# Routing stage of a one-core vision block: a softplus in two column parts, the shared expert's first clips behind both, and slot numbers computed ahead of the slot tables

## The chip, the cores and the metric

The kernel runs on one core of one Trainium2 chip. The metric is the device time of one execution in microseconds (us). Before the change it was 1161.28 us, the median of three runs (1160.69 to 1163.78).

## What is computed

The reference builds token rows with a state space kernel, puts a class token in front, adds causal attention over layer-normalized rows, and then adds a mixture of experts. Only the last part is touched. For its 2056 token rows it reads:

```python
logits = flat @ router_w.T                            # 32 experts
scores = jnp.sqrt(jax.nn.softplus(logits))
_, idx = jax.lax.top_k(scores + expert_bias, K)       # K = 4
topv = jnp.take_along_axis(scores, idx, axis=1)
topv = topv / (topv.sum(axis=-1, keepdims=True) + 1e-20)
out = sum over experts of p[:, e] * swiglu(flat, gate_w[e], up_w[e], down_w[e])
out = out + swiglu(flat, shared_gate_w, shared_up_w, shared_down_w)
```

where swiglu clips the gate and the up product to -7..7 and multiplies silu(gate) by up before the down product. A shared expert sees every row.

## The kernel before, in words

The kernel is a chain of blocks: the state space stage, attention, routing (`route_stage`, line 1110 on) and the expert stage (`expert_stage`). Each block ends with a barrier of all engines, so the expert stage begins only when the last engine has finished routing.

`route_stage` holds the tokens in 17 tiles of 128 rows (NT = 17, the last one nearly empty), in groups of four tiles (GROUPS, five groups: tiles 0 to 3, 4 to 7, 8 to 11, 12 to 15, and 16). Every engine has its own program, written out by hand in a fixed order, and the engines meet at semaphores.

- The start. TensorE (PE) transposes rows, makes logits and transposes them back, group by group. ScalarE (ACT) copies each group's logits into `L` (line 1359) and counts `lt_taken` up. L is 128 partitions by 17 x 32 = 544 columns.
- VectorE (DVE) waits for all five groups (line 1480) and for two DMAs that stored zeros out of a tile it is about to overwrite (`zero_done`). Then it computes softplus on all 544 columns at once: an exponential (`exponential`, lines 39 to 52, 15 instructions), a quotient (lines 1486 to 1488), its square, and a series (lines 1491 to 1496). That is 31 instructions, each of which waits for the one before (`done`). Between the square and the series stands `clipped(0)`. ACT takes the root (line 1386) after `sp_ready`. DVE refines it (lines 1499 to 1504), then goes on to `clipped(1)`, to the top four of each row (lines 1508 to 1518), and to the mask of chosen experts (line 1528).
- The shared expert. `gate_up(q)` on PE makes the gate and up products of group q into four PSUM banks. `clipped(q)` on DVE clips the two gate banks (line 1449), then the two up banks (line 1452), and counts `gu_taken`; ACT computes silu in place (line 1383); DVE multiplies the two (line 1458). `gate_up(q)` for q above 0 waits for `gu_taken`, so for the up clips of the group before. `down(q)` multiplies by the down weights, one tile at a time, into two banks, and for each tile waits until DVE has emptied the bank two tiles ago with `add_shared` (line 1464, semaphore `y_taken`).
- PE's order after the logits is `gate_up(0)`, `gate_up(1)`, `down(0)`, `gate_up(2)`, the ranks out of the mask (lines 1312 to 1320), `down(1)`, `gate_up(3)`, `down(2)`, `gate_up(4)`, `down(3)`, `table` of tiles 0 to 7, `down(4)`, `table` of tiles 8 to 16 (line 1301), and last three small products that turn the column `infoc` into one row, `rowp` (line 1334).
- DVE's order after the ranks is: positions, `infoc` (lines 1579 to 1581), `match_slots` and `match_rows` of groups 0 and 1 (lines 1472, 1477), `clipped(3)`, `match_slots(2)`, `add_shared(2, 0)`, `add_shared(2, 1)`, `clipped(4)`, `add_shared(3, ...)`, `match_slots` of groups 3 and 4, `add_shared(4, 0)`; then `slot_rows` out of the tables (lines 1598 to 1606), and last the slot numbers out of `rowp` (lines 1609 to 1624), 14 small instructions that write `slot_info` and `slot_first`. The expert stage reads all three.
- GpSimd (POOL) builds the row selectors of tiles 8 to 16 (line 1637) once the positions are there. SyncE's queue (SP) stores the token rows and the 17 output tiles.

Of the kernel before, what the change touches and what calls it, by code (L numbers as in the profile page):

```python
# [17 lines left out]
NT = 17  # L18
# [3 lines left out]
WBUF = 8  # L22
# [1086 lines left out]
def route_stage(nc, T, H, slot_info, slot_first, slot_rows):  # L1109
# [19 lines left out]
    with ExitStack() as ctx:  # L1129
# [71 lines left out]
        with nc.Block() as block:  # L1201
# [26 lines left out]
            def _(pe):  # L1228
# [93 lines left out]
                last.then_inc(rank_full, 1)  # L1322
                down(1)
                gate_up(3)
                down(2)
                gate_up(4)
                down(3)
# [1 line left out]
                table(range(0, HALF))  # L1329
                down(4)  # L1330
                table(range(HALF, NT))
                pe.wait_ge(info_ready, 1)
                for k in range(3):
                    last = M(rowp[0:1, 128 * k:128 * k + 128], infoc[:, k:k + 1], ident[:], start=(k == 0), stop=True,
                             skip_group_check=True)
                last.then_inc(row_full, 1)

            @block.scalar
            def _(act):
                A = nc.scalar  # L1340
                def normalize(t):
                    k = [p for p, part in enumerate(STATS) if t in part][0]
                    act.wait_ge(shift_ready, k + 1)
                    A.activation(xa[:, t, 0:DM], H[:, t, :], ACT.Identity, bias=nmr[:, t:t + 1],
                                 scale=rstd[:, t:t + 1]).then_inc(xa_ready, 1)

                normalize(1)
                for q in range(len(GROUPS) + 2):
# [12 lines left out]
                    if 1 <= q <= len(GROUPS):  # L1361
                        n = 128 * len(GROUPS[q - 1])
                        act.wait_ge(lg_full, q)
                        A.copy(lT[:, 0:n], lg[:, 0:n]).then_inc(lg_taken, 1)
                def select_slots(g):
                    tiles = GROUPS[g]
                    act.wait_ge(eq_ready, g + 1)
                    if tiles[0] >= SB:
                        act.wait_ge(table_used, 1)
                    t0 = tiles[0] % SB  # L1370
                    A.activation(slotsel[:, t0:t0 + len(tiles), :, 0, :], eqs[g % 2][:, 0:len(tiles)], ACT.Copy,
                                 scale=rowid[:]).then_inc(eq_read, 1)
                    for k, t in enumerate(tiles):
                        A.activation(slotsel[:, t % SB, :, 1, :], eqs[g % 2][:, k], ACT.Copy, scale=float(t + 1)).then_inc(slotsel_ready, 1)
                    act.wait_ge(eq_read, g + 1)

                for q, tiles in enumerate(GROUPS):
                    n = 128 * len(tiles)
                    if q == 3:
                        select_slots(0)  # L1380
                        select_slots(1)
                    act.wait_ge(gate_ready, q + 1)
                    A.activation(gc[:, :, 0:n], gc[:, :, 0:n], ACT.Silu).then_inc(silu_ready, 1)
                    if q == 0:
                        act.wait_ge(sp_ready, 1)
                        A.activation(score[:].rearrange("p t e -> p (t e)"), w[2][:].rearrange("p t e -> p (t e)"),
                                     ACT.Sqrt).then_inc(root_ready, 1)
                    if q == 3:
                        select_slots(2)
                for g in range(3, len(GROUPS)):  # L1390
                    select_slots(g)

            @block.vector
            def _(dve):
# [71 lines left out]
                def match_slots(g):  # L1466
                    tiles = GROUPS[g]
                    r, n = slice(tiles[0], tiles[-1] + 1), len(tiles)
                    if g >= 2:
# [2 lines left out]
                    V.tensor_tensor(eqs[g % 2][:, 0:n], iota[:, 0:NS].unsqueeze(1).unsqueeze(1).to_broadcast([128, n, 4, NS]),  # L1472
                                    posf[:, 0, r, :].unsqueeze(3).to_broadcast([128, n, 4, NS]), ALU.is_equal).then_inc(eq_ready, 1)

                def match_rows(tiles):
                    r, n = slice(tiles[0], tiles[-1] + 1), len(tiles)
                    V.tensor_tensor(rowsel[:, r], iota[:].unsqueeze(1).unsqueeze(1).to_broadcast([128, n, 4, 128]),
                                    posf[:, 1, r, :].unsqueeze(3).to_broadcast([128, n, 4, 128]), ALU.is_equal).then_inc(rowsel_ready, n)

                dve.wait_ge(lt_taken, len(GROUPS))  # L1480
                dve.wait_ge(zero_done, 32)
                e, s, s2, p = (flat(x) for x in w)
                scale = flat(w[2]).bitcast(i32)
                done(V.scalar_tensor_tensor(out=e, in0=flat(L), scalar=-1.0, in1=flat(L), op0=ALU.mult, op1=ALU.min))
                exponential(V, done, e, e, s, p, scale)
                done(V.tensor_scalar(s, e, 2.0, None, ALU.add))
                done(V.reciprocal(s2, s))
                done(V.tensor_tensor(s, e, s2, ALU.mult))
                done(V.tensor_tensor(s2, s, s, ALU.mult))
                clipped(0)  # L1490
                done(V.tensor_scalar(p, s2, 1.0 / (2 * TERMS + 1), None, ALU.mult))
                for k in range(TERMS - 1, 0, -1):
                    done(V.scalar_tensor_tensor(out=p, in0=p, scalar=1.0 / (2 * k + 1), in1=s2, op0=ALU.add, op1=ALU.mult))
                done(V.scalar_tensor_tensor(out=p, in0=p, scalar=1.0, in1=s, op0=ALU.add, op1=ALU.mult))
                done(V.tensor_scalar(s, flat(L), 0.0, None, ALU.max))
                V.scalar_tensor_tensor(out=s2, in0=p, scalar=2.0, in1=s, op0=ALU.mult, op1=ALU.add).then_inc(sp_ready, 1)

                dve.wait_ge(root_ready, 1)
                done(V.tensor_scalar(s, flat(score), 1e-19, None, ALU.max))
# [57 lines left out]
                for k in range(4):  # L1557
# [27 lines left out]
                match_rows(GROUPS[1])  # L1585
                clipped(3)
                match_slots(2)
                add_shared(2, 0)
                add_shared(2, 1)
                clipped(4)  # L1590
# [13 lines left out]
                done(V.scalar_tensor_tensor(out=tabf[:, 2, :], in0=tabf[:, 0, :], scalar=spare[:], in1=tabf[:, 1, :],  # L1604
                                            op0=ALU.mult, op1=ALU.add))
                done(V.tensor_copy(slot_rows[:], tabf[:, 2, :]))

                dve.wait_ge(row_full, 1)
                V.tensor_scalar(infor[:, 0, :], rowp[0:1, 0:128], float(NE - 1), None, ALU.min)
                done(V.tensor_scalar(infor[:, 3, :], rowp[0:1, 0:128], float(NE), None, ALU.is_lt))  # L1610
                V.tensor_reduce(out=infor[:, 4, 0:1], in_=infor[:, 3, :].rearrange("o (g f) -> o g f", f=UN)[:, :, 0],
                                axis=AX.X, op=ALU.add)
                done(V.tensor_copy(infor[:, 1, :], rowp[0:1, 128:256]))
                V.memset(infor[:, 2, 0:1], 1.0)
                V.tensor_tensor(infor[:, 2, 1:128], infor[:, 1, 1:128], infor[:, 1, 0:127], ALU.not_equal)
                done(V.tensor_copy(infoi[:], infor[:, 1, :]))
                done(V.tensor_scalar(infoi[:], infoi[:], WBUF - 1, None, ALU.bitwise_and))
                si = slot_info[:].rearrange("o (s f) -> o s f", f=4)
                V.tensor_copy(si[:, :, 0], infor[:, 0, :])
                V.tensor_copy(si[:, :, 1], infor[:, 2, :])  # L1620
                V.tensor_copy(si[:, :, 2], infoi[:])
                done(V.tensor_copy(si[:, :, 3], infor[:, 3, :]))
                V.tensor_copy(si[:, 127, 3:4], infor[:, 4, 0:1])
                V.tensor_scalar(slot_first[:], rowp[0:1, 256:384], float(LAND_SEED), None, ALU.add)

            @block.gpsimd
            def _(pool):
# [376 lines left out]
```

## Time and profile before

| what | before |
|---|---|
| runs | 1160.69, 1161.28, 1163.78 us |
| the profiled execution's own time | 1163.05 us |
| its span | 1161.3 us |
| TensorE busy / VectorE busy in the span | 84% / 49% |
| mean granted TensorE clock | 0.923 of full |
| routing stage, from the first DVE instruction to the last | 475.8 to 632.0 us of the span |

Times in the rows further down are microseconds from the span's start, one execution. A clock of 1.00 is TensorE's upper level (2.4 GHz), 0.50 the lower (1.2 GHz). In a timeline row, the first number is the start, the second how long the group of instructions took from its first start to its last end, and the bracket says how long the engine sat idle before it and what ended that. PEld are weight loads of TensorE, and one matmul call in f32 leaves two records.

### The profile page before, as it was taken

What the parts mean: (1) busy time and instruction counts of PE and PEld (TensorE: products, weight loads), DVE (VectorE), ACT (ScalarE), POOL (GpSimd) and SP (SyncE); (2) the same over time, 40 slices, a digit from 0 to 9 for tenths busy, and PEclk for the clock granted to TensorE, in tenths of its full rate; (3) what the DMA queues carried; (4) which work ended last, traced back from release to release, by engine and by line L of the source; (5) the groups of instructions that cost most, each with busy time, mean ns of one, the idle gap of its engine ahead of it and who ended that gap; (6) DMA issues with size and microseconds to landing.
All of it is one profiled execution on the core that took longest, in us unless ns stands there. A gap on an engine that the chain in (4) does not pass through costs nothing. (4 is left out here: it accounts for less than half of the span.)

```text
span 1161.3 us, 19889 instructions
## 1 busy us (share of the span) xinstructions
PE 972.1 (84%) x4806; PEld 565.2 (49%) x4807; DVE 569.2 (49%) x1609; ACT 374.8 (32%) x857; POOL 387.1 (33%) x550
## 2 busy tenths in 40 slices
PE   0454647999999987497986799999999999999994
PEld 0254646667766753353434344444444444444442
DVE  8999924656666653639873122222222222222221
ACT  2578522454445423241031122222222222222221
POOL 1000013122333200200083255555555555555544
PEclk9877667999999988689988799999999999999998
DMA  4034414112222200100422457767786886866684
GB/s 165 0 74 92 101 30 101 35 32 57 58 57 57 57 3 2 65 19 1 175 79 87 148 116 233 202 146 199 204 245 142 269 252 180 216 153 149 160 285 75
DMA packets 59555, 137.10 MB, mean 118 GB/s; under 512 B 23488, under 2 KB 25152, under 8 KB 54736
## 3 DMA queue, kind: packets, MB, share of 16 engines
q1 hardware_dynamic: 40208, 89.36, 23.5%
q0 software_dynamic: 19296, 47.10, 19.9%
q8 instruction: 27, 0.44, 0.2%
q14 instruction: 24, 0.20, 0.0%
HBM read 176.23 MB, written 35.70 MB: 183 GB/s over the span
## 5 line engine op out<-in xcount | busy, mean ns | idle before, releaser
L1757 PE MATMUL ex_gu<-ex_wt,ex_xT 128*128 x684 | 324.8, 598 | 8.9 <-issue 7.6
L1849 DVE TENSOR_SCALAR ex_gc<-ex_gu 128x256 f32<-128x256 f32 x85 | 36.1, 425 | 360.7 <-PE ex_gu L1757 360.7
L1757 PEld LDWEIGHTS ex_gu<-ex_wt,ex_xT 128*128 128x128 f32 x684 | 124.5, 192 | 133.4 <-issue 133.3
L1910 POOL DMA_INDIRECT out_dram<-ex_ys,ex_sidx x84 | 133.9, 1594 | 157.5 <-ACT ex_ys L1827 72.3
L1803 PE MATMUL ex_y<-ex_wt,ex_actT 128*128 x336 | 158.1, 593 | 0.0
L1877 POOL DMA_INDIRECT ex_xg<-x_rows,ex_gidx x90 | 91.3, 1015 | 73.5 <-POOL ex_gidx L1874 71.4
L937 DVE CUSTOM_DVE_ANT_0 at_masked<-at_S,at_mask 128x129 f32<-128x129 f32 (+1 forms) x256 | 80.6, 352 | 65.7 <-PE at_S L623 65.2
L1821 ACT ACTIVATE ex_sil<-ex_gc 128x256 f32<-128x256 f32 x85 | 35.4, 416 | 178.2 <-DVE ex_gc L1849 178.2
L1827 ACT ACTIVATE ex_ys<-ex_y,ex_share 128x512 f32<-128x512 f32 x84 | 57.7, 687 | 107.4 <-PE ex_y L1803 104.8
L413 PE MATMUL ssm_ps<-ssm_v,ssm_q 64*64 64x64 f32 x1024 | 48.4, 280 | 47.5 <-DVEq L375 47.5
L1065 POOL TENSOR_TENSOR at_cl<-at_watt,at_ch 128x512 fp32r<-128x512 f32 x16 | 20.5, 1279 | 170.4 <-ACT at_ch L781 170.4
L1803 PEld LDWEIGHTS ex_y<-ex_wt,ex_actT 128*128 128x128 f32 x336 | 57.4, 191 | 40.1 <-issue 40.1
L623 PE MATMUL at_S<-at_KS,at_QS 96*128 96x258 f32 x256 | 64.8, 335 | 9.0 <-DVE at_nmax L937 6.7
L413 PEld LDWEIGHTS ssm_ps<-ssm_v,ssm_q 64*64 64x64 f32 x1024 | 47.1, 188 | 49.5 <-DVEq L375 49.5
L1748 PEld LDWEIGHTS ex_tx<-ex_ident,ex_xg 128*128 128x128 f32 x344 | 43.2, 142 | 53.9 <-issue 53.9
L835 ACT ACTIVATE at_pt<-at_X 128x512 f32<-128x512 f32 x96 | 52.4, 595 | 49.3 <-PE at_X L647 32.3
L1882 POOL COPY ex_share<-ex_xg 128x1 f32 x86 | 66.1, 769 | 2.6 <-DMA ex_xg<-x_rows,ex_gidx 2.6
L1835 ACT COPY ex_actT<-ex_ta 128x256 f32<-128x256 f32 x84 | 31.3, 372 | 107.2 <-PE ex_ta L1794 107.2
L1885 POOL COPY ex_sidx<-slot_rows 128x1 uint32 (+1 forms) x85 | 65.1, 766 | 0.0
L1277 PE MATMUL rt_p<-rt_xT,rt_sgu 128*128 128x512 f32 (+1 forms) x160 | 61.4, 543 | 3.6 <-DVE rt_uc L1452 2.9
L1637 POOL TENSOR_SCALAR rt_rowsel<-rt_iota,rt_posf 128x128 bf16<-128x128 f32 x36 | 30.8, 870 | 94.2 <-DVE rt_posf L1572 94.2
L1845 DVE COPY ex_xT<-ex_tx 128x512 f32<-128x512 f32 x86 | 58.6, 681 | 6.1 <-PE ex_tx L1748 6.1
(301 smaller groups left out, 1686.3 us busy)
## 6 DMA issues: line engine op xcount, KB each, us to landing
ex_wt<-in_wexp_dram SPq DMA_DIRECT2D x89, 1536.0 KB
at_QS<-at_qh SPq DMA_DIRECT2D x64, 128.0 KB, 2.4
x_rows<-rt_xa SPq DMA_DIRECT2D x16, 272.0 KB
at_QS<-at_ql SPq DMA_DIRECT2D x32, 128.0 KB, 2.4
out_dram<-H SPq DMA_DIRECT2D x16, 256.0 KB
ssm_rows<-ssm_c SPq DMA_DIRECT2D x7, 512.0 KB, 3.8
H<-ssm_rows SPq DMA_DIRECT2D x14, 256.0 KB
at_watt<-in_watt_dram SPq DMA_DIRECT2D x1, 1536.0 KB, 8.4
```

What stands on the lines that cost most here:

```text
L413: last = nc.tensor.matmul(ps[n][h, i, :], q[h, r, i].rearrange("q c a -> q (c a)"), v[h, r, i, :], start=(r == 0), stop=(r == 1))
L623: M(S[k % 2][:, 0:NK], QS[0:STACK, b % 2, p, h // 4, h % 4, :], KS[0:STACK, b % 2, :], start=True, stop=True).then_inc(s_full, 1)
L937: V.tensor_tensor_reduce(masked[:, k % 2, 0:keys], S[k % 2][:, 0:keys], mask[:, 257 - keys:257], -1.0, 3.0e38, ALU.add, ALU.min, nmax[:, p ...
L1277: last = M(gu[m][:, 0:n], sgu[:, kc, 128 * m:128 * m + 128], xT[:, kc, 128 * tiles[0]:128 * tiles[0] + n], start=(kc == 0), stop=(kc == KC ...
L1757: last = M(gu[n % 2][:], xT[n % 2][:, kc, :], wt[:, bass.ds(base + kc * 2 * FF, 2 * FF)], start=(kc == 0), stop=(kc == KC - 1))
L1803: last = M(yb[n % 2][:], actT[:, c, :], wt[:, bass.ds(base + KC * 2 * FF + c * DM, DM)], start=(c == 0), stop=(c == FC - 1))
L1827: A.activation(ys[n][:], yb[n % 2][:], ACT.Copy, scale=share[:, n:n + 1]).then_inc(y_ready, 1)
L1845: V.tensor_copy(xT[n % 2][:].rearrange("p k t -> p (k t)"), tx[:]).then_inc(tx_taken, 1)
L1877: P.indirect_dma_start(xg[n % 4][:], None, T["x2"], bass.IndirectOffsetOnAxis(ap=gidx[n % 4][:], axis=0)).then_inc(gathered[n % 4], 16)
L1882: P.tensor_copy(share[:, n % 4:n % 4 + 1], xg[n % 4][:, bass.ds(expert + DM, 1)]).then_inc(share_ready, 1)
L1885: P.tensor_copy(sidx[n % UN][:], slot_rows[:, bass.ds(slot, 1)]).then_inc(sidx_ready, 1)
L1910: P.indirect_dma_start(T["acc"], bass.IndirectOffsetOnAxis(ap=sidx[n][:], axis=0), ys[n][:], None, compute_op=ALU.add).then_inc(scattered[ ...
```

## The change: what it does

The softplus chain is made a function of a column range and is run twice: on groups 0 and 1 (tiles 0 to 7, 256 columns) as soon as these two have been copied, then on tiles 8 to 16 (288 columns). `clipped(0)` moves from the middle of the chain to behind both parts, and ACT's root waits for both. The three small products of line 1334 move on PE from the very end to between `gate_up(3)` and `down(2)`, and the 14 instructions of the slot numbers move on DVE from the very end to between `match_slots(2)` and `add_shared(2, 0)`.

```diff
@@ PE
                 down(1)
                 gate_up(3)
+                pe.wait_ge(info_ready, 1)
+                for k in range(3):
+                    last = M(rowp[0:1, 128 * k:128 * k + 128], infoc[:, k:k + 1], ident[:], start=(k == 0), stop=True,
+                             skip_group_check=True)
+                last.then_inc(row_full, 1)
                 down(2)
                 gate_up(4)
...
                 table(range(HALF, NT))
-                pe.wait_ge(info_ready, 1)
...
@@ ACT
                     if q == 0:
-                        act.wait_ge(sp_ready, 1)
+                        act.wait_ge(sp_ready, 2)
@@ DVE
+                def number_slots():
+                    dve.wait_ge(row_full, 1)
...
+                def odds(first, end):
+                    e, s, s2, p, logit = (flat(x)[:, NE * first:NE * end] for x in w + [L])
+                    done(V.scalar_tensor_tensor(out=e, in0=logit, scalar=-1.0, in1=logit, op0=ALU.mult, op1=ALU.min))
+                    exponential(V, done, e, e, s, p, s2.bitcast(i32))
+                    done(V.tensor_scalar(s, e, 2.0, None, ALU.add))
+                    done(V.reciprocal(s2, s))
+                    done(V.tensor_tensor(s, e, s2, ALU.mult))
+                    done(V.tensor_tensor(s2, s, s, ALU.mult))
+                def series(first, end):
...
+                    V.scalar_tensor_tensor(out=s2, in0=p, scalar=2.0, in1=s, op0=ALU.mult, op1=ALU.add).then_inc(sp_ready, 1)
+                split = GROUPS[2][0]
+                dve.wait_ge(lt_taken, 2)
+                dve.wait_ge(zero_done, 32)
+                odds(0, split)
+                series(0, split)
                 dve.wait_ge(lt_taken, len(GROUPS))
-                dve.wait_ge(zero_done, 32)
+                odds(split, NT)
+                series(split, NT)
+                clipped(0)
...
...
                 clipped(3)
                 match_slots(2)
+                number_slots()
                 add_shared(2, 0)
...
                 done(V.tensor_copy(slot_rows[:], tabf[:, 2, :]))
-                dve.wait_ge(row_full, 1)
...
```

## Rows read from the trace of the kernel before

**Rows 1.** Windows: busy us (instructions) of PE, PEld, DVE, ACT, POOL, granted clock, DMA
```profile
512.00:515.50 3.50, 3.50 (x5) 1.52 (x6) 3.33 (x6) 1.19 (x1) 0.00 (x0) 0.52 0.00 0
...
548.00:551.30 3.30, 0.00 (x0) 0.00 (x0) 3.27 (x6) 1.06 (x1) 0.00 (x0) 1.00 0.01 2
...
601.50:608.30 6.80, 6.64 (x8) 2.53 (x8) 1.35 (x3) 2.81 (x5) 6.80 (x13) 0.56 0.30 116
```
**Rows 2.** Timeline around the start of the softplus chain
```profile
504.99 0.27 ACT L1359 COPY rt_L<-rt_p 128x128 f32<-128x128 f32 x1 [0.23 <-PE rt_p L1257]
...
511.92 0.73 DVE L1484 SCALAR_TENSOR_TENSOR rt_w<-rt_L 128x544 f32<-128x544 f32 x1 [16.87 <-ACT rt_L L1359]
...
511.94 15.68 PE L1277 MATMUL rt_p<-rt_xT,rt_sgu 128*128 128x512 f32 x32 [0.28 <-ACT rt_L L1359]
```
**Rows 3.** Groups by shape, first stage: busy us, mean ns, idle before
```profile
L51 DVE SCALAR_TENSOR_TENSOR ssm_setup<-ssm_setup 128x256 f32<-128x256 f32 x6 | 2.5, 425 | 0.2
...
L39 DVE TENSOR_SCALAR ssm_setup<-ssm_setup 128x256 f32<-128x256 f32 x1 | 0.3, 295 | 3.4 <-DMA ssm_setup<-in_log_dt_dram 3.4
```
**Rows 4.** Timeline: the same kinds of instruction on 544 columns in routing
```profile
512.68 0.44 DVE L39 TENSOR_SCALAR rt_w<-rt_w 128x544 f32<-128x544 f32 x1
...
522.86 3.55 DVE L1487 RECIPROCAL rt_w<-rt_w 128x544 f32<-128x544 f32 x1
...
532.10 5.28 DVE L1493 SCALAR_TENSOR_TENSOR rt_w<-rt_w 128x544 f32<-128x544 f32 x7
```
**Rows 5.** Timeline: the first clips and the second gate and up products
```profile
527.97 1.29 DVE L1449 TENSOR_SCALAR rt_gc<-rt_p 128x512 f32<-128x512 f32 x2
...
530.36 1.28 ACT L1386 ACT_TABLE_LOAD   x1
...
530.50 14.00 PE L1277 MATMUL rt_p<-rt_xT,rt_sgu 128*128 128x512 f32 x32 [2.89 <-DVE rt_uc L1452]
...
531.62 0.44 DVE L1491 TENSOR_SCALAR rt_w<-rt_w 128x544 f32<-128x544 f32 x1
```
**Rows 6.** Timeline: the root, the second clips, and PE behind them
```profile
539.41 0.66 ACT L1386 ACTIVATE rt_score<-rt_w 128x544 f32<-128x544 f32 x1 [7.76 <-DVE rt_w L1496]
...
540.10 0.44 DVE L1499 TENSOR_SCALAR rt_w<-rt_score 128x544 f32<-128x544 f32 x1 [0.72 <-ACT rt_score L1386]
...
546.92 1.29 DVE L1449 TENSOR_SCALAR rt_gc<-rt_p 128x512 f32<-128x512 f32 x2
...
551.31 3.70 PE L1287 MATMUL rt_p<-rt_sdn,rt_actT 128*128 128x512 f32 x8 [3.38 <-DVE H L1464]
```
**Rows 7.** Timeline: the mask on DVE and the first rank product on PE
```profile
562.92 0.44 DVE L1528 CAST rt_mask<-rt_w 128x544 bf16<-128x544 f32 x1
...
568.97 0.38 PE L1312 MATMUL rt_p<-rt_mask,rt_upper 128*128 128x512 bf16 x1
```
**Rows 8.** Timeline: around the place that the slot numbers move to
```profile
594.82 3.60 PE L1287 MATMUL rt_p<-rt_sdn,rt_actT 128*128 128x512 f32 x8
...
600.81 1.28 DVE L1464 TENSOR_TENSOR H<-H,rt_p 128x512 f32<-128x512 f32 x2
...
601.54 6.64 PE L1287 MATMUL rt_p<-rt_sdn,rt_actT 128*128 128x512 f32 x8 [3.12 <-DVE H L1464]
```
**Rows 9.** Timeline: the tail of the stage
```profile
624.35 3.35 PE L1301 MATMUL rt_p<-rt_slotsel,rt_rowsel 128*128 128x204 bf16 x36 [0.30 <-PE rt_p L1287]
...
627.63 0.82 PE L1334 MATMUL rt_p<-rt_ident,rt_infoc 128*1 128x128 f32 x6
...
629.30 0.28 DVE L1609 TENSOR_SCALAR rt_infor<-rt_p 1x128 f32<-1x128 f32 x1
...
631.72 0.27 DVE L1624 TENSOR_SCALAR slot_first<-rt_p 1x128 int32<-1x128 f32 x1
```
**Rows 10.** Timeline of POOL, routing stage
```profile
586.31 30.76 POOL L1637 TENSOR_SCALAR rt_rowsel<-rt_iota,rt_posf 128x128 bf16<-128x128 f32 x36 [94.16 <-DVE rt_posf L1572]
```
**Rows 11.** Timeline of SP's queue: the last nine output tiles
```profile
601.52 23.59 SPq L1222 DMA_DIRECT2D out_dram<-H  x9
```
**Rows 12.** Timeline: PE's first expert products, after a long idle stretch
```profile
645.68 6.76 PE L1757 MATMUL ex_gu<-ex_wt,ex_xT 128*128 x8 [7.64 <-issue]
```

More of the change, by code:

```diff
@@ L1331, in _ @@
                 table(range(HALF, NT))
-                pe.wait_ge(info_ready, 1)
[L1333 to L1336, printed above, removed]
             @block.scalar
@@ L1473, in match_slots @@
                                     posf[:, 0, r, :].unsqueeze(3).to_broadcast([128, n, 4, NS]), ALU.is_equal).then_inc(eq_ready, 1)
+                def number_slots():
+                    dve.wait_ge(row_full, 1)
+                    V.tensor_scalar(infor[:, 0, :], rowp[0:1, 0:128], float(NE - 1), None, ALU.min)
+                    done(V.tensor_scalar(infor[:, 3, :], rowp[0:1, 0:128], float(NE), None, ALU.is_lt))
+                    V.tensor_reduce(out=infor[:, 4, 0:1], in_=infor[:, 3, :].rearrange("o (g f) -> o g f", f=UN)[:, :, 0],
+                                    axis=AX.X, op=ALU.add)
+                    done(V.tensor_copy(infor[:, 1, :], rowp[0:1, 128:256]))
+                    V.memset(infor[:, 2, 0:1], 1.0)
+                    V.tensor_tensor(infor[:, 2, 1:128], infor[:, 1, 1:128], infor[:, 1, 0:127], ALU.not_equal)
+                    done(V.tensor_copy(infoi[:], infor[:, 1, :]))
+                    done(V.tensor_scalar(infoi[:], infoi[:], WBUF - 1, None, ALU.bitwise_and))
+                    si = slot_info[:].rearrange("o (s f) -> o s f", f=4)
+                    V.tensor_copy(si[:, :, 0], infor[:, 0, :])
+                    V.tensor_copy(si[:, :, 1], infor[:, 2, :])
+                    V.tensor_copy(si[:, :, 2], infoi[:])
+                    done(V.tensor_copy(si[:, :, 3], infor[:, 3, :]))
+                    V.tensor_copy(si[:, 127, 3:4], infor[:, 4, 0:1])
+                    V.tensor_scalar(slot_first[:], rowp[0:1, 256:384], float(LAND_SEED), None, ALU.add)
                 def match_rows(tiles):
@@ new lines, in series @@
+                def series(first, end):
+                    e, s, s2, p, logit = (flat(x)[:, NE * first:NE * end] for x in w + [L])
+                    done(V.tensor_scalar(p, s2, 1.0 / (2 * TERMS + 1), None, ALU.mult))
+                    for k in range(TERMS - 1, 0, -1):
+                        done(V.scalar_tensor_tensor(out=p, in0=p, scalar=1.0 / (2 * k + 1), in1=s2, op0=ALU.add, op1=ALU.mult))
+                    done(V.scalar_tensor_tensor(out=p, in0=p, scalar=1.0, in1=s, op0=ALU.add, op1=ALU.mult))
+                    done(V.tensor_scalar(s, logit, 0.0, None, ALU.max))
+                    V.scalar_tensor_tensor(out=s2, in0=p, scalar=2.0, in1=s, op0=ALU.mult, op1=ALU.add).then_inc(sp_ready, 1)
@@ L1480, in _ @@
+                split = GROUPS[2][0]
[3 more added lines that the diff above has]
+                series(0, split)
                 dve.wait_ge(lt_taken, len(GROUPS))
-                dve.wait_ge(zero_done, 32)
+                odds(split, NT)
+                series(split, NT)
+                clipped(0)
                 e, s, s2, p = (flat(x) for x in w)
-                scale = flat(w[2]).bitcast(i32)
-                done(V.scalar_tensor_tensor(out=e, in0=flat(L), scalar=-1.0, in1=flat(L), op0=ALU.mult, op1=ALU.min))
@@ L1485, in _ @@
[L1485 to L1493, printed above, removed]
@@ L1494, in _ @@
-                done(V.scalar_tensor_tensor(out=p, in0=p, scalar=1.0, in1=s, op0=ALU.add, op1=ALU.mult))
-                done(V.tensor_scalar(s, flat(L), 0.0, None, ALU.max))
-                V.scalar_tensor_tensor(out=s2, in0=p, scalar=2.0, in1=s, op0=ALU.mult, op1=ALU.add).then_inc(sp_ready, 1)
                 dve.wait_ge(root_ready, 1)
@@ L1606, in _ @@
                 done(V.tensor_copy(slot_rows[:], tabf[:, 2, :]))
-                dve.wait_ge(row_full, 1)
[L1609 to L1624, printed above, removed]
             @block.gpsimd
```

## The prediction

> **What bounds the kernel now.** The chain of waits that the page follows back covers only the last few microseconds of GpSimd's queue, so it says nothing here; I read windows first, then the timeline of the routing stage. The question for each edit is who waits for whom at that place. After the last logits have been copied, TensorE starts the shared expert at 511.94 [rows 2] and its list ends with the tables at 627.70 [rows 9]. In between it has only a handful of pauses, and I looked at what ends each. The first is 2.89 us, ended by VectorE's up clips [rows 5]. The second is 3.38 us, ended by add_shared [rows 6]. One of 1.8 us stands before the second half of down(1), and the fourth is 3.12 us, ended by add_shared again [rows 8]. So this stage is TensorE's fixed list of products plus the times at which that list stands behind VectorE. VectorE's softplus chain itself is not what holds the stage: the mask is finished at 563.36, and TensorE, which has to come to the rank products in its own order, takes it up only at 568.97, 5.6 us later [rows 7]. After the tables, VectorE alone works: the table's last steps, then the slot numbers from 629.30 to 631.99 [rows 9], and then the barrier.
>
> The clock matters too. After some idle stretches TensorE runs at its lower level: the granted clock is 0.52 in the first 3.5 us of the shared expert and 0.56 over the 6.8 us behind the fourth pause, where eight products take 6.64 us, against 3.60 us for eight just before it [rows 1, 8]. In the 3.3 us pause at 548 the clock stayed at 1.00 [rows 1].
>
> **Edit 1, the chain in two parts.** The first part can start when group 1's logits are copied, at 504.99 + 0.27 = 505.26, so near 505.3 and 6.6 us before the old start at 511.92 [rows 2]. The idle stretch of 16.87 us ahead of the old start says that VectorE is free. Now the price of two parts. Both kinds of instruction exist on 256 and on 544 columns: 0.425 and 0.725 us for a two-input one, 0.295 and 0.44 us for a one-input one [rows 3, 4]. That is 0.30 us and 0.145 us for 288 more columns, 1.04 and 0.50 ns each, and leaves 0.16 us that does not shrink with the width. Seven two-input ones in a row take 5.28 us, so one starts every 0.76 us and 0.035 us lie between them. An instruction of this chain thus costs about 0.195 us before its first column. The chain has 31: 21 with two inputs, 9 with one, and the reciprocal of 3.55 us [rows 4], which has the same fixed part and 6.2 ns a column.
> - 256 columns: 21 x 0.46 + 9 x 0.33 + 1.79 = 14.4 us, from 505.3 to 519.7.
> - 288 columns: 21 x 0.493 + 9 x 0.347 + 1.99 = 15.5 us, from 519.7 to 535.2.
>
> The old chain took 16.05 us up to 527.97 and 7.76 us from 531.62 to the root, 23.8 together [rows 5, 6]. The two parts take 29.9. So the head start of 6.6 us is spent almost wholly on 31 x 0.195 = 6.0 us of fixed cost.
>
> The Trainium skill's page "Perfetto Trace Analysis", section "Optimizing Scalar/DVE Operations", puts the access overhead of a VectorE instruction at about 60 ns, with the profiled latency about twice this because the later half overlaps with the next instruction. By that figure the split would cost 31 x 0.06 = 1.9 us, an estimate from the page, and the gate and up products below would be 4.2 us less late. I take the rows: here each instruction waits for the completion of the one before, so there is nothing to overlap with, and the trace shows 0.195.
>
> **Edit 2, clipped(0) behind both parts.** It starts at 535.2 instead of 527.97, 7.2 us later. Two chains hang on it.
> - The root. silu follows the gate clips, and the table for the root was loaded 2.39 us after the clips began, in 1.28 us [rows 5]. So the root can start at 535.2 + 2.39 + 1.28 = 538.9, ends at 539.5, and VectorE goes on at 539.6 against 540.10 [rows 6]. The part that the edit looks at gains 0.5 us. VectorE then reaches clipped(1) at 546.4.
> - gate_up(1). It waits for the up clips, which end 2.5 us after the first clip starts: 537.7 against 530.50 [rows 5]. TensorE, done with gate_up(0) at 527.6 [rows 2], now stands for 10.1 us instead of 2.9, and nothing in its list may pass. I expect it to come back at the lower clock, as after the 7.64 us of idle [rows 12] and after 3.12 us [rows 8]. The price is bounded by three rows: 15.68 against 14.00 us for the same 32 products, so 1.7 us [rows 2, 5]; and eight slow products, 6.64 against 3.60 us, so 3.0 us [rows 8], likewise 6.76 us [rows 12]. I take 2.4, midway, as this row has 32 products like the first and a long pause like the last. gate_up(1) then ends at 537.7 + 14.0 + 2.4 = 554.1.
>
> VectorE, ready for clipped(1) at 546.4, waits until 554.15. Before, it came to it at 546.92 [rows 6], with the products long there. From here on everything that either engine does stands in the order it had, 7.2 us later: clips, add_shared, the second half of down(0) (its pause shrinks from 3.4 to about 1.0 us, which is the part of the delay that comes back), gate_up(2), the ranks. The mask keeps its 5.6 us of slack over TensorE, as both have moved alike.
>
> The clock term is the loose one. The Trainium skill's page "TensorE: Matmul & The Clock Gate", section "What's actually happening", says that the number of slow products after a pause changes from run to run of one kernel, since the monitor runs freely. By it no single count carries over, and the sum would lie anywhere between 6.5 and 7.8 us; the three rows above differ in just that way.
>
> **Edit 3, the three small products.** They go in behind gate_up(3), where infoc is ready: POOL's start at 586.31 [rows 10] marks the positions, infoc is a few small instructions behind it, and gate_up(3) ends at 595. They cost up to 0.82 us of TensorE [rows 9]. The cover is the fourth pause: TensorE waits for add_shared(2, 0) after the first half of down(2) anyway, so 0. Without it, +0.8. At the end they lay beside VectorE's table work, so their going is worth 0.
>
> **Edit 4, the slot numbers.** From 629.30 to 631.99 they are 2.7 us alone at the end of the stage, and all of that goes [rows 9]. In the new place they stand ahead of add_shared(2, 0), and the second half of down(2) waits for just that: it starts 0.73 us behind 600.81 [rows 8]. So the fourth pause grows by 2.7 us, to about 5.0 (less the 0.8 above), and down(2), gate_up(4), down(3) and the tables all follow. Net 0: the time is moved, not hidden. The clock behind this pause was already low for all eight products, so I add nothing; if this time only four are slow, 1.4 us come back, and if the low stretch reached into gate_up(4) it would be up to 3.4 us more. Other queues stay covered: POOL's selectors, shifted by 7.2, end at 624.3 and are wanted at 634.3 [rows 9, 10]. SP's last store leaves its queue at 625.1 before [rows 11] and 9.9 us later after, 635.0, while VectorE ends near 639.2.
>
> **Sum.** +7.2 (the late gate_up(1), 7.2 of waiting and 2.4 of clock, less the 2.4 us by which the second pause shrinks) + 0 + 2.7 - 2.7 = +7.2 us. The expert stage starts with weight loads at the barrier and moves as a block. The profiled execution took 1163.05 us, so 1170.25; it lies 1.8 us above the median of 1161.28, and against the median the sum is 1168.5.
>
> **Rivals.** A difference under 0.3%, 3.5 us, is about what a measurement of this kernel can't tell from none.
> - The forecast, TensorE's list is held up at gate_up(1): +5.1 us (1.7 of clock here and 1.4 back at the next pause) to +7.8, or +8.6 where the small products are not covered. 0.79.
> - The fixed cost is smaller here than in the first stage, a third of the 6.0 us. Then clipped(0) starts at 531.2 and gate_up(1) is 3.2 us late; with the short slow stretch of 1.7 us it ends at 549.4, and clipped(1) at 546.92 is delayed by 2.5: 1163.8. Against it: the 256-column rows are of the very same function, chained in the same way [rows 3]. 0.08. (About a third is what the Trainium skill's "Perfetto Trace Analysis", cited above, would make of it.)
> - Faster. If VectorE's chain to the ranks, and not TensorE, set the end of this part, the 0.5 us at the root would count, and if VectorE had room ahead of add_shared(2, 0), the 2.7 us would too: 1161.3 - 3.2 = 1158.1. It decides from the point where VectorE's mask is later than TensorE's arrival at the ranks; rows 7 show 5.6 us the other way, and the fourth pause is ended by VectorE [rows 8]. 0.03.
> - More slow clock behind the 5 us pause, reaching into gate_up(4), on top of the forecast: +10.6, 1171.9 against the median. For it: the longer pause. 0.08.
> - The split does not start early (the stored zeros are late, or the group copies are): then both parts begin at 511.9 and the sum is +13.8, 1175. Against: the zeros come from a tile set before 495, ten microseconds ahead. 0.02.
>
> The likeliest gives 1168.5. The range takes the clock's bounds and about 1 us for the median of three runs that themselves span 3.1: 1164.4 to 1171.8. Slower by over 0.3% (above 1164.8): 0.89; same 0.08; faster 0.03.
>
> **What would show it.** Right: VectorE's first softplus instruction near 505.3 with 256 columns; the first gate clip near 535.2; a pause of about 10 us on TensorE ended by the up clips; a clock near 0.5 for its first 3 to 7 us; VectorE idle 7 to 8 us ahead of the second clips, ended by TensorE; slot numbers ahead of the add of tile 8, and a pause of 4 to 5 us ahead of down(2)'s second half; the stage's last instruction near 639. Wrong: first clips before 532, or the rank products at the same time as before (568.97), or the add of tile 8 not later than the rest of the shift.

## The result, and the profile after

| | before | after |
|---|---|---|
| median | 1162.06 us (12 runs, 1156.42 to 1165.67) | 1167.11 us (12 runs, 1163.54 to 1170.57) |
| ratio after to before | | 1.0042, 95% interval 1.0028 to 1.0057 |
| profiled execution / its span | 1163.05 / 1161.3 us | 1166.93 / 1165.0 us |

The change makes the kernel slower, by 4.9 us (3.3 to 6.6) at the earlier median. The parts of one execution differ by some microseconds between executions whatever routing does, so the comparison that counts is that of the routing stage alone. I take it from its first VectorE instruction (the memset of line 1407) to the first transfer of the expert stage on SP's queue: 475.83 to 632.24 before, 479.84 to 642.56 after, so 156.4 against 162.7 us. The two ends of the stage, before and after:

```profile
475.83 0.06 DVE L1407 MEMSET rt_mhalf<- 128x1 f32 x1 [0.34 <-PEq L546]
632.24 0.36 SPq L1704 DMA_DIRECT2D ex_ident<-in_ident_dram  x1
```
```profile
479.84 0.06 DVE L1407 MEMSET rt_mhalf<- 128x1 f32 x1 [0.34 <-PEq L546]
642.56 0.36 SPq L1718 DMA_DIRECT2D ex_ident<-in_ident_dram  x1
```

The changed kernel's attention happened to end 4.0 us later; take 4.0 off its times to lay them beside the earlier ones.

The timeline of VectorE after, around the two parts of the chain and the first and second clips:

```profile
508.98 0.42 DVE L1502 SCALAR_TENSOR_TENSOR rt_w<-rt_L 128x256 f32<-128x256 f32 x1 [9.93 <-ACT rt_L L1359]
...
522.91 0.42 DVE L1516 SCALAR_TENSOR_TENSOR rt_w<-rt_w 128x256 f32<-128x256 f32 x1
523.26 0.45 DVE L1502 SCALAR_TENSOR_TENSOR rt_w<-rt_L 128x288 f32<-128x288 f32 x1
...
538.57 1.28 DVE L1449 TENSOR_SCALAR rt_gc<-rt_p 128x512 f32<-128x512 f32 x2
...
542.94 0.44 DVE L1530 TENSOR_SCALAR rt_w<-rt_score 128x544 f32<-128x544 f32 x1 [0.64 <-ACT rt_score L1386]
...
558.27 1.29 DVE L1449 TENSOR_SCALAR rt_gc<-rt_p 128x512 f32<-128x512 f32 x2 [8.54 <-PE rt_p L1277]
```

The first part starts early and with 256 columns. The two parts take 14.3 and 15.3 us. The clips begin 58.7 us into the stage, against 52.1 before [rows 5]. These 6.6 us are a sum of three: the chain starts 7.0 us earlier in the stage, its two parts take 5.8 us more than the old chain's 23.8, and the 7.8 us of the series, which used to follow the clips, now stand ahead of them. The root's refinement begins 63.1 us into the stage, 1.2 earlier than before [rows 6]. What the head start bought is then lost at once: VectorE stands 8.54 us ahead of the second clips, and the bracket names TensorE's gate and up products.

TensorE's timeline after:

```profile
515.63 14.00 PE L1277 MATMUL rt_p<-rt_xT,rt_sgu 128*128 128x512 f32 x32 [0.28 <-ACT rt_L L1359]
541.10 17.08 PE L1277 MATMUL rt_p<-rt_xT,rt_sgu 128*128 128x512 f32 x32 [11.47 <-DVE rt_uc L1452]
...
562.66 3.70 PE L1287 MATMUL rt_p<-rt_sdn,rt_actT 128*128 128x512 f32 x8 [1.05 <-DVE H L1464]
...
580.32 0.38 PE L1312 MATMUL rt_p<-rt_mask,rt_upper 128*128 128x512 bf16 x1
...
606.25 0.82 PE L1327 MATMUL rt_p<-rt_ident,rt_infoc 128*1 128x128 f32 x6
607.00 3.70 PE L1287 MATMUL rt_p<-rt_sdn,rt_actT 128*128 128x512 f32 x8
615.56 5.39 PE L1287 MATMUL rt_p<-rt_sdn,rt_actT 128*128 128x512 f32 x8 [4.86 <-DVE H L1464]
```

and its windows over the long pause, the first products behind it, and the same for the fourth pause (busy us of the five engines, granted clock, DMA):

```profile
529.60:541.10 11.50, 0.03 (x1) 0.00 (x0) 10.91 (x22) 1.20 (x2) 0.00 (x0) 0.68 0.00 0
541.10:544.60 3.50, 3.50 (x4) 1.50 (x5) 2.83 (x3) 3.08 (x3) 0.00 (x0) 0.50 0.02 5
544.60:548.00 3.40, 3.40 (x6) 1.42 (x5) 3.33 (x3) 0.00 (x0) 0.00 (x0) 0.60 0.00 0
548.00:558.20 10.20, 10.20 (x25) 4.55 (x24) 1.66 (x3) 0.00 (x0) 0.00 (x0) 1.00 0.00 0
610.70:615.50 4.80, 0.00 (x0) 0.00 (x0) 4.62 (x17) 3.24 (x5) 4.80 (x6) 1.00 0.00 0
615.50:619.00 3.50, 3.44 (x4) 1.51 (x5) 0.60 (x2) 0.14 (x1) 3.50 (x7) 0.51 0.39 150
```

Before gate_up(1) there are 11.5 us of nothing, where there were 2.89 [rows 5]. The clock falls to its lower level inside this pause and stays there for most of the next 6.9 us, so gate_up(1) takes from 541.10 to 558.18, 17.1 us against 14.00. The second pause has shrunk from 3.38 to 1.05 us, and the ranks begin 100.5 us into the stage, against 93.1 [rows 7]: 7.3 us late. That is 6.6 us of later start of gate_up(1), 3.1 us of lower clock in it, less the 2.3 us that the second pause gives back, within rounding. The fourth pause is 4.86 us, against 3.12 [rows 8].

What became of the slot numbers, in VectorE's timeline after (they start behind match_slots(2), line 1472, and the last row is the stage's last instruction):

```profile
610.37 1.85 DVE L1472 TENSOR_TENSOR rt_eqs<-rt_iota,rt_posf 128x1632 bf16<-128x1632 f32 x1
612.14 0.27 DVE L1478 TENSOR_SCALAR rt_infor<-rt_p 1x128 f32<-1x128 f32 x1
...
614.64 0.27 DVE L1493 TENSOR_SCALAR slot_first<-rt_p 1x128 int32<-1x128 f32 x1
614.84 1.26 DVE L1464 TENSOR_TENSOR H<-H,rt_p 128x512 f32<-128x512 f32 x2
...
641.84 0.21 DVE L1638 CAST slot_rows<-rt_tabf 128x102 uint32<-128x102 f32 x1
```

The 2.7 us from 612.14 to 614.84 stand right ahead of the add for which TensorE waits, and the stage now ends with `slot_rows` (compare [rows 9]). The sum of the stage: +7.3 up to the ranks, +0.8 for the small products, +1.8 for the grown fourth pause (2.7 for the slot numbers, less what the small products cover), -1.25 for the eight products behind it, which take 5.39 instead of 6.64 us, and -2.5 at the end, where 2.7 us of work have left. From the unrounded times this is +6.3.

### The profile page after: what moved, and what is told of

It is laid out like the page before. It is cut to its first block and busy times, and to the rows that moved or that the text cites. A ratio compares the mean times of both kernels' runs of the same rounds, so it can differ in the third digit from the quotient of the medians.

```text
span 1165.0 us, 19919 instructions
## 1 busy us (share of the span) xinstructions
PE 973.5 (84%) x4806; PEld 565.6 (49%) x4807; DVE 573.5 (49%) x1640; ACT 375.0 (32%) x857; POOL 386.5 (33%) x550
## 5 line engine op out<-in xcount | busy, mean ns | idle before, releaser
L1277 PE MATMUL rt_p<-rt_xT,rt_sgu 128*128 128x512 f32 (+1 forms) x160 | 62.8, 552 | 12.2 <-DVE rt_uc L1452 11.5
L1762 PEld LDWEIGHTS ex_tx<-ex_ident,ex_xg 128*128 128x128 f32 x344 | 43.3, 142 | 52.1 <-issue 52.1
```

The costliest lines, as they stand in the source:

```text
L1277: last = M(gu[m][:, 0:n], sgu[:, kc, 128 * m:128 * m + 128], xT[:, kc, 128 * tiles[0]:128 * tiles[0] + n], start=(kc == 0), stop=(kc == KC ...
```

## Experiments

Times are medians; "before" is always the kernel before, timed on the same chip in the same rounds. The ratio and its interval are those recorded with the runs, and the ratio can differ from that of the two medians beside it (order alone: 1.0056, where the medians give 1.0072). "Stage" is the routing stage of the profiled execution, measured as above. It repeats well: the unchanged kernels were profiled a second time.

| kernel | time | before | ratio (95%) | stage |
|---|---|---|---|---|
| before, again | 1163.05 | 1162.47 | 1.0006 (0.9992 to 1.0019) | 156.7 |
| after, again | 1168.05 | 1162.47 | 1.0060 (1.0036 to 1.0084) | 162.5 |
| chain alone | 1168.58 | 1161.86 | 1.0053 (1.0032 to 1.0074) | 163.8 |
| slots alone | 1163.22 | 1161.86 | 1.0013 (0.9994 to 1.0032) | 155.5 |
| clips between | 1164.34 | 1161.86 | 1.0009 (0.9988 to 1.0030) | 157.6 |
| order alone | 1170.18 | 1161.86 | 1.0056 (1.0030 to 1.0082) | 160.8 |
| filled pause | 1167.03 | 1163.28 | 1.0028 (1.0012 to 1.0045) | 161.1 |
| after, slots in the gap | 1164.29 | 1162.47 | 1.0023 (1.0006 to 1.0041) | 158.2 |
| slots in the gap | 1154.98 | 1163.28 | 0.9928 (0.9909 to 0.9947) | 152.5 |
| adds first | 1155.25 | 1163.28 | 0.9939 (0.9922 to 0.9955) | 149.5 |
| second clips early | 1158.56 | 1163.28 | 0.9955 (0.9939 to 0.9971) | 152.8 |
| clips and adds early | 1156.05 | 1162.47 | 0.9953 (0.9936 to 0.9970) | 148.0 |

**Each half of the change alone.** The chain's edits on the kernel before, the end left as it was:

```diff
+                odds(0, split)
+                series(0, split)
+                dve.wait_ge(lt_taken, len(GROUPS))
+                odds(split, NT)
+                series(split, NT)
+                clipped(0)
```

> The softplus chain in two parts with clipped(0) behind both (edits 1 and 2), the slot numbers left at the end. Theory (TensorE's list is held up at gate_up(1), and the slot numbers only change their place): the pause of TensorE ahead of gate_up(1) is 10 to 11.5 us, the routing stage is 5.5 to 7.5 us longer than before, the time within 1 us of the changed kernel's. Rival (the slot numbers' move pays for its 2.7 us): this kernel is 2.7 us slower than the changed one. Rival (their move costs): it is about 2.7 us faster than the changed one.

The pause is 11.47 us, gate_up(1) takes 17.07, the stage is 7.4 us longer than before. That is 1.1 more than with the whole change, and accounted for by the eight products behind the fourth pause (6.72 against 5.39 us). The two groups, TensorE's timeline:

```profile
539.00 17.07 PE L1277 MATMUL rt_p<-rt_xT,rt_sgu 128*128 128x512 f32 x32 [11.47 <-DVE rt_uc L1452]
...
610.79 6.72 PE L1287 MATMUL rt_p<-rt_sdn,rt_actT 128*128 128x512 f32 x8 [3.12 <-DVE H L1464]
```

The time stands at 1.0053, within the interval of the whole change. The two intervals overlap so widely that the times alone would not exclude a gain or a loss of 2.7 us from the slot numbers' move; the stages do. So this half is the whole loss.

The other half alone, with the old chain (the three small products move too, as in the change):

```diff
                 match_slots(2)
+                number_slots()
                 add_shared(2, 0)
```

> Edits 3 and 4 alone: the old chain on 544 columns with clipped(0) inside, the three small products behind gate_up(3), the slot numbers ahead of add_shared(2, 0). Theory: the stage as long as before within 1.5 us (2.7 us leave the end and the pause ahead of down(2)'s second half grows from 3.1 to about 5 us; the clock behind it can give back or take up to 1.7). Rival (hidden in the pause): 2.7 us faster, the pause stays 3.1. Rival (the longer pause lengthens the slow stretch): 2 to 3 us slower.

Its fourth pause, TensorE's timeline:

```profile
598.80 0.82 PE L1327 MATMUL rt_p<-rt_ident,rt_infoc 128*1 128x128 f32 x6
599.55 3.70 PE L1287 MATMUL rt_p<-rt_sdn,rt_actT 128*128 128x512 f32 x8
608.12 5.34 PE L1287 MATMUL rt_p<-rt_sdn,rt_actT 128*128 128x512 f32 x8 [4.87 <-DVE H L1464]
```

The pause grew to 4.87 us, and no time was gained. The stage is 0.9 us shorter; the shorter slow stretch alone (5.34 against 6.64) gives 1.3.

**Order or split?** The split costs VectorE fixed time, the order keeps TensorE waiting; two kernels take them apart. In the first the changed kernel's clips move up:

```diff
                 odds(split, NT)
-                series(split, NT)
                 clipped(0)
+                series(split, NT)
```

> The changed kernel with clipped(0) ahead of the second part's series instead of behind it. Theory: gate_up(1) starts 2.0 us later than before instead of 7, its pause is about 5 us, VectorE reaches clipped(1) at nearly the old place; the routing stage is between 0.4 us shorter and 2.6 us longer than before, by whether the clock is low behind the pause. Rival (the 6 us of fixed cost that two parts add to VectorE are the loss, wherever the clips stand): about as slow as the changed kernel, 5 us and more above before.

In the second nothing is split, and only the order changes:

```diff
                 done(V.tensor_tensor(s2, s, s, ALU.mult))
-                clipped(0)
...
                 V.scalar_tensor_tensor(out=s2, in0=p, scalar=2.0, in1=s, op0=ALU.mult, op1=ALU.add).then_inc(sp_ready, 1)
+                clipped(0)
```

> The kernel before with one chain on 544 columns, and only clipped(0) moved behind it. Theory (the order is the loss, not the split): clips at 7.8 us later than before, a pause of 10 to 12 us ahead of gate_up(1), the stage 6 to 8 us longer than before, though no instruction is added. Rival (the split's fixed cost is the loss): no slower than before.

TensorE's timeline of the first (clips between):

```profile
533.95 16.05 PE L1277 MATMUL rt_p<-rt_xT,rt_sgu 128*128 128x512 f32 x32 [4.78 <-DVE rt_uc L1452]
...
554.49 3.70 PE L1287 MATMUL rt_p<-rt_sdn,rt_actT 128*128 128x512 f32 x8 [1.06 <-DVE H L1464]
```

and of the second (order alone):

```profile
541.85 16.57 PE L1277 MATMUL rt_p<-rt_xT,rt_sgu 128*128 128x512 f32 x32 [10.53 <-DVE rt_uc L1452]
...
613.14 3.70 PE L1287 MATMUL rt_p<-rt_sdn,rt_actT 128*128 128x512 f32 x8 [3.12 <-DVE H L1464]
```

The first has all 62 instructions of the split chain, with the clips ahead of the last 11. It can't be told from before in time (1.0009), though its pause is 4.78 us and gate_up(1) takes 16.05. The second has no split and the clips behind the chain. It is as slow as the changed kernel, and its ranks begin 7.3 us late. Its stage is only 4.4 us longer, short of the 6 to 8 expected, because the eight products behind its fourth pause ran at the upper clock, 3.70 us against 6.64. So the order makes the loss by itself, and the fixed cost of the split, wherever the clips stand, does not. It is not free either: in the changed kernel it spends the head start. By the sum in the section before, without its 5.8 us the clips would come only 0.8 us late even behind both parts; this is an estimate, and no run shows it.

**The clock's share.** Twelve products that nobody needs, in the long pause of the changed kernel (this one adds work; it leaves none out):

```diff
                 gate_up(0)
+                for k in range(12):
+                    M(rank[0][:], sgu[:, k % KC, 0:128], xT[:, k % KC, 0:512], start=True, stop=True, skip_group_check=True)
                 gate_up(1)
```

> The changed kernel with twelve more products of 512 columns between gate_up(0) and gate_up(1), into a bank that nobody reads before it is written anew: it adds work, and keeps TensorE busy for about 10 of its 11.5 us pause. Theory (3 us of the loss are the low clock behind the long pause): gate_up(1) takes 14.0 us instead of 17.1 from the same start, and the stage is 3 us shorter than the changed kernel's, 159.7. Rival (the slow stretch has other causes, as the start of a group of products): gate_up(1) stays at 17 us, the stage as long or longer.

```profile
530.13 10.46 PE L1307 MATMUL rt_p<-rt_xT,rt_sgu 128*128 128x512 f32 x24
540.43 13.90 PE L1277 MATMUL rt_p<-rt_xT,rt_sgu 128*128 128x512 f32 x32
```

Kept busy, TensorE runs gate_up(1) in 13.90 us instead of 17.1 (and 17.02 in the second profile of the changed kernel), and the ranks begin 97.5 us into the stage instead of 100.5 (the trace lacks this kernel's first rank product; the next group starts 97.7 us in, and elsewhere 0.2 behind the first). So 3 us of the 7.3 are the lower clock behind the pause. The stage is shorter by 1.6 instead of the 3 expected, since behind this kernel's fourth pause all eight products were slow (6.71 us against 5.39); the time moves from 1.0042 to 1.0028, with intervals that overlap.

**The same clock in the kernel before.** The expectation of its second profile:

> The kernel before, unchanged, for a second profile. If the parts outside routing differ only by chance, its attention part ends anywhere between 475 and 480 us, its wait for the first weights is 10.6 to 13.4 us, its tail 12 to 17 us, and its routing stage 156 us, with 1.0 as the ratio. If the change alters these parts, they are again 475.8, 13.4 and 17.0 us.

```profile
532.08 17.02 PE L1277 MATMUL rt_p<-rt_xT,rt_sgu 128*128 128x512 f32 x32 [2.87 <-DVE rt_uc L1452]
548.95 3.60 PE L1287 MATMUL rt_p<-rt_sdn,rt_actT 128*128 128x512 f32 x8
553.60 3.70 PE L1287 MATMUL rt_p<-rt_sdn,rt_actT 128*128 128x512 f32 x8 [1.06 <-DVE H L1464]
```

Here gate_up(1) of the kernel before is slow too, behind a pause of 2.87 us, and yet the stage takes 156.7 us as in the first profile, 156.4. The second pause has shrunk from 3.38 to 1.06 us and paid for most of it: TensorE was waiting for VectorE there anyway, so 2.3 us of slow clock are free. In the changed kernel that cover is already used up by the late start. The slow gate_up(1) is the usual case here, and the 14.00 us of [rows 5] the exception: of the five profiles in which gate_up(1) follows a pause of 2.87 to 2.89 us, four have 16.98 to 17.04 us. So the change does not bring the slow stretch into most executions; it takes away what covered it.

Of the parts outside routing, two moved as the first half of the expectation says: attention ends at 477.9, and the wait for the first weights is 11.0 us. The tail (from the last gate and up product of the expert stage to the end) is 18.1 us, beyond its 12 to 17. Over the fourteen profiles of this study, that wait is 10.6 to 13.4 us and the tail 12.5 to 18.1. Both profiles of the changed kernel have short tails (13.3 and 12.9) and both of the kernel before long ones (17.0 and 18.1), but the filled pause, with the changed chain, has 17.9 and the slots in the gap, with the old one, 13.0. Whether the tail is tied to the change stays open; the whole time outside routing (the span less the stage) is 1004.9 us in both profiles of before, and 1002.3 and 1005.2 in those of after.

The changed kernel once more:

> The changed kernel, unchanged, for a second profile on the chip of the others. Theory: the routing stage is 162 to 164 us (by the clock behind the fourth pause), 3 to 7 us slower than before in time.

The stage is 162.5 us. The time is 5.6 us above before by the medians and 7.0 (4.2 to 9.8) by the ratio, which agrees with the first measurement within the intervals.

**Where the slot numbers would be free.** VectorE before is idle ahead of clipped(4), when the two adds are done. There the numbers go, in the kernel before and in the changed one:

```diff
                 match_slots(2)
-                number_slots()
                 add_shared(2, 0)
                 add_shared(2, 1)
+                number_slots()
```

> Edits 3 and 4 alone, but with the slot numbers behind add_shared(2, 1), where VectorE of the kernel before is idle for 3.3 us before gate_up(4) is done. Theory (2.7 us of VectorE at the end are worth 2.7 us only where nobody waits for what stands behind them): the pause ahead of down(2)'s second half shrinks from 3.1 to about 2.4 us (by the small products), the stage is 2.7 us shorter than before, and up to 3 us more if the clock stays high behind the shorter pause: 1156 to 1160. Rival (the end of the stage is held by the tables or the stores, not by the slot numbers): no gain.

> The changed kernel with the slot numbers behind add_shared(2, 1). Theory (their place, not their time, is what kept the change from gaining 2.7 us): 2.7 us off the changed kernel's routing stage from the slot numbers, up to 3 more where the clock stays high, so 157 to 160 us, and 3 to 6 us faster than the changed kernel. Rival: their place makes no difference, the stage stays at 162 us or above.

TensorE in the first of the two, on the kernel before:

```profile
599.00 3.70 PE L1287 MATMUL rt_p<-rt_sdn,rt_actT 128*128 128x512 f32 x8
604.88 5.39 PE L1287 MATMUL rt_p<-rt_sdn,rt_actT 128*128 128x512 f32 x8 [2.18 <-DVE H L1464]
```

and in the second, on the changed kernel:

```profile
605.94 3.70 PE L1287 MATMUL rt_p<-rt_sdn,rt_actT 128*128 128x512 f32 x8
611.82 3.70 PE L1287 MATMUL rt_p<-rt_sdn,rt_actT 128*128 128x512 f32 x8 [2.18 <-DVE H L1464]
```

The pause falls to 2.18 us in both. The stages are 152.5 (3.9 less than before) and 158.2 us (4.4 less than the changed kernel), of which 2.7 are the slot numbers and 1.25 and 1.65 the clock behind the pause. In time the changed kernel so mended is 3.8 us below the unmended (1164.29 against 1168.05) and still slower than before, 1.0023. The other is at 0.9928, 8.4 us from six runs, more than the 3.9 of its stage and more than I expected. Its profile has 999.6 us outside routing (the span less the stage), against 1004.9 before, and no instruction was changed there; why stays open.

**Further versions.** With `add_shared(2, 0)` ahead of `match_slots(2)`, on the kernel before with the slots in the gap:

```diff
                 clipped(3)
-                match_slots(2)
                 add_shared(2, 0)
+                match_slots(2)
                 add_shared(2, 1)
                 number_slots()
```

> The kernel of the slot numbers in the gap, with add_shared(2, 0) ahead of match_slots(2) as well. Theory (the fourth pause is VectorE's 1.8 us of match_slots plus the clock): the pause shrinks to about 0.8 us, down(2)'s second half takes 3.7 us instead of 6.6, the stage is 7 us shorter than before, about 1155. Rival: POOL's selectors or ACT's slot selectors of tiles 8 to 11 come late for the second table, and hold 2 to 4 us of it back.

```profile
601.63 3.70 PE L1287 MATMUL rt_p<-rt_sdn,rt_actT 128*128 128x512 f32 x8 [0.41 <-DVE H L1464]
```

The pause is 0.41 us and the products behind it run at the upper clock: 149.5 us of stage, as expected. The second table waits no longer than before (0.30 us, as in [rows 9]), so the rival is out. The time, 0.9939, can't be told from that of the slots in the gap. Then, on top of it, `clipped(1)` ahead of the last three steps of the root (lines 1502 to 1504):

```diff
                 done(V.tensor_tensor(p, s2, p, ALU.mult))
+                clipped(1)
                 done(V.tensor_tensor(p, p, flat(score), ALU.add))
...
-                clipped(1)
                 add_shared(0, 0)
```

> The kernel with the adds first, and clipped(1) ahead of the last three steps of the root's refinement, about 2 us earlier. Theory: the second pause shrinks from 3.4 to about 1.4 us where gate_up(1) ran at the high clock, and not at all where it ran slow (the pause then covers the slow stretch already); the stage 7 to 9 us shorter than before, 1153 to 1155. Rival (the mask then comes late for the ranks): the first rank product waits for the mask, and nothing more is gained.

```profile
553.43 1.23 DVE L1458 TENSOR_TENSOR rt_actT<-rt_gc,rt_uc 128x1024 f32<-128x1024 f32 x1
554.57 0.72 DVE L1523 TENSOR_TENSOR rt_w<-rt_w,rt_score 128x544 f32<-128x544 f32 x1
555.32 0.44 DVE L1524 TENSOR_SCALAR rt_score<-rt_w 128x544 f32<-128x544 f32 x1
555.80 0.73 DVE L1525 TENSOR_TENSOR rt_w<-rt_score,rt_eb 128x544 f32<-128x544 f32 x1
556.56 1.28 DVE L1464 TENSOR_TENSOR H<-H,rt_p 128x512 f32<-128x512 f32 x2
```

This failed, and neither theory had said so: 152.8 us, 3.3 more than without. gate_up(1) ran slow in this execution (16.98 us), so the clips began no earlier, and the three steps, 2.0 us, now stood between them and the add for which TensorE waited. The second pause was 3.06 us, against 1.06 in the adds-first kernel, whose gate_up(1) was as slow (17.04), and the eight products behind it took 5.19 instead of 3.70. With the adds moved up as well:

```diff
                 clipped(1)
+                add_shared(0, 0)
                 done(V.tensor_tensor(p, p, flat(score), ALU.add))
...
-                add_shared(0, 0)
```

> The kernel with the adds first, and clipped(1) and add_shared(0, 0) both ahead of the last three steps of the root. Theory (with clipped(1) alone ahead, the three steps stood between it and the add that TensorE waited for): the second pause is 1.1 to 1.4 us whether gate_up(1) ran slow or not, the stage 147 to 149.5 us, 0 to 2 us shorter than with the adds first, and the time 7 to 10 us below before. Rival (the mask then comes late for the ranks): the first rank product waits and the stage is longer again.

The second pause is 1.06 us and the stage 148.0, the shortest of all. (In this one profile gate_up(0) ran at the upper clock and gate_up(1) took 15.41 us behind a pause of 4.57; the case of a gate_up(1) of 17 us was not seen.) In time it is at 0.9953 (0.9936 to 0.9970), 5.5 us (3.5 to 7.4) below before, where 7 to 10 were expected. The slots in the gap and the adds first stand at 8.4 and 7.1 us below by their ratios, from six runs each, and the three intervals overlap: which of the three is best is not shown.

## Why the prediction was right

The forecast was slower by 7.2 us, 1168.5 (1164.4 to 1171.8), with slower at 0.89. It is slower by 4.9 (3.3 to 6.6), and the median of 1167.11 lies in the range. The stage, to which the sum belongs, grew by 6.3 and, between the second profiles, by 5.9.

- Edit 1. The fixed cost of about 0.195 us an instruction held: 14.3 and 15.3 us against 14.4 and 15.5. The split cost 5.8 us, so 0.186 for each of the 31 instructions, and the rival's third of it, 2 us, is out. The Trainium skill's "Perfetto Trace Analysis" (section "Optimizing Scalar/DVE Operations") with its 60 ns, and with about twice this as profiled latency, lies below what this chain of instructions that wait for each other took; the measurement decides.
- Edit 2, the root. It gained 1.2 us instead of 0.5, since the clips came 58.7 us into the stage and not 59.4; the gain was lost, as forecast, in front of clipped(1), where VectorE stood 8.54 us (7.7 forecast).
- Edit 2, gate_up(1). The start was forecast at 61.9 us into the stage and came at 61.3. The pause was 11.5 us in one profile and 9.8 in the other, by whether gate_up(0) began at the lower clock, and the start is the same in both since VectorE sets it. The clock cost 3.1 and 3.0 us there, not 2.4. The lower bound of 1.7 came from a place that is not alike: TensorE had stood for only 0.28 us ahead of those products [rows 2]. Behind the long pauses here the price was 2.6 (order alone, 16.57 us) to 3.1. The filled pause shows that it is the clock.
- The second pause gave back 2.3 us (2.4 forecast). The ranks came 7.3 us late (7.2 forecast). That closeness is partly luck: the start was 0.6 us earlier than forecast and the clock 0.7 us dearer, and the two cancel.
- Edit 3. The small products stood in the fourth pause's cover, at no cost.
- Edit 4. Net 0 held: the pause grew to 4.86 us (5.0 forecast), and the slots alone gain nothing that is clear of noise.
- What was mis-sized. The eight products behind the fourth pause took 5.39 and 5.35 us in the changed kernel's two profiles, not 6.64. I had kept them as they were and named 1.4 us that might come back; 1.25 did. That is the difference between the sum of 7.2 and the 6.3 of the stage, less small terms. The page "TensorE: Matmul & The Clock Gate" of the Trainium skill (section "What's actually happening") says that one kernel had 6, 11 or 14 slow products at its start in different runs. The rows agree, behind a pause inside a kernel: the same 32 products of gate_up(1) of the kernel before took 14.00 us in one execution and 17.02 in another.
- The last 1.4 us, between the stage's 6.3 and the measured 4.9, lie within the interval of the ratio.
- The range was wider than its stated working. The forecast's own terms, +5.1 to +8.6, and 1 us either way give 1165.4 to 1170.9; the text has 1164.4 to 1171.8. The measured median lies in the narrower one too.

The rival on the other side, faster by VectorE's chain, is out: in the chain-alone kernel the root came early and the kernel was slower by as much.

## What to carry to other kernels

Ask of each instruction that is moved up in an engine's order who waits for the ones that now stand behind it, not how busy its engine is: here 7.8 us of a chain came to stand ahead of the clips that free TensorE's banks, and the idle time of VectorE that was to be used did not lie on the path. Work at the end of a stage is a gain only when its new place is one where no other engine waits for what stands behind it; the same 14 instructions are worth nothing ahead of the add and shorten the stage by 2.7 us behind it. And a pause of TensorE can cost a second time, at a lower clock behind it, unless another pause further on absorbs that.

## What the runs showed of the hardware that I had not expected

- The lower clock comes behind short pauses too, but not each time: gate_up(1) of the kernel before took 14.00 us behind a pause of 2.89 us in one execution, and 17.02 us behind 2.87 us in another. It also comes where no pause is long: gate_up(0), ahead of which TensorE stood for 0.7, 0.4 and 0.3 us between small products, took 15.68 to 15.70 us in ten of the fourteen profiles and 14.00 in four. The eight products behind a pause of 3.12 us took 6.64, 6.69, 6.72 and once 3.70 us; behind 4.86 to 4.88 us they took 5.34 to 5.39 in three profiles and 6.56 and 6.71 in two. Even behind 2.18 us they took 5.39 once and 3.70 once. Behind pauses of 9.8 to 11.5 us the price for 32 products was 2.6 to 3.1 us each time.
- The clock falls inside the pause and not at its start. In the 11.5 us pause the granted clock is 1.00 up to 533.6 us, 4 us after TensorE stopped, 0.54 in the microsecond after that and 0.50 from then on. In the 2.87 us pause of the kernel before's second profile it is 1.00 at first and 0.78 over the last 1.6 us; in the 2.89 us pause of its first profile it stays at 1.00.
- Outside routing, where no instruction was changed, single parts of an execution differ by several microseconds: attention ended between 475.8 and 480.5 us over the profiles here, and the tail behind the last gate and up product of the expert stage lasted 12.5 to 18.1.
